# Shifted chunks moved as 112 partitions and a rest, and a residual that travels with the routed rows

**Profiler page.** How to read it: one execution, slowest core, us unless ns; L and a number is a source line. 1 busy time by engine, 2 the same in 40 slices (tenths; PEclk the granted TensorE clock), 3 DMA queues, 4 the chain that set the end, 5 groups by cost and what they waited for, 6 DMA issues and landing times. The chain is left out here.

```text
span 1925.4 us, 42434 instructions
## 1 busy us (share of the span) xinstructions
PE 1585.1 (82%) x13842; PEld 1029.5 (53%) x13842; DVE 1379.9 (72%) x2515; ACT 970.8 (50%) x2357; POOL 650.3 (34%) x494
## 2 busy tenths in 40 slices
PE   4599989999999999999853933699999999976193
PEld 3233333333333333333543833699999999976083
DVE  6789988998998998999260331488888988975222
ACT  4167777777777777777620211144444444432020
POOL 5400000000000000000034421487988888842632
PEclk9689999999999999999956967799999999996597
DMA  3200000000000000000082120011112111105323
GB/s 111 92 19 19 17 13 19 19 19 18 14 18 20 19 19 15 16 19 11 1 277 75 39 55 20 36 39 50 44 44 54 44 44 54 44 12 180 131 68 105
DMA packets 88425, 91.93 MB, mean 48 GB/s; under 512 B 11316, under 2 KB 72876, under 8 KB 87988
## 3 DMA queue, kind: packets, MB, share of 16 engines
q1 hardware_dynamic: 84148, 81.17, 14.1%
q0 software_dynamic: 4096, 8.46, 1.2%
HBM read 40.91 MB, written 25.56 MB: 35 GB/s over the span
## 5 line engine op out<-in xcount | busy, mean ns | idle before, releaser
L566 DVE TENSOR_REDUCE chunk_max<-ps_max 128x1 f32<-128x512 f32 (+3 forms) x1280 | 705.2, 605 | 90.2 <-PE ps_max L671 65.9
L615 ACT ACTIVATE probs<-ps_s 128x512 f32<-128x512 f32 (+3 forms) x1280 | 612.6, 535 | 203.3 <-PE ps_s L663 146.4
L1429 POOL TENSOR_TENSOR lane_products<-L,q 128x1024 f32<-128x1024 f32 x176 | 411.2, 2373 | 156.4 <-DMA L<-ident_rows 105.2
L644 PE MATMUL ps_s<-Qs,Ks 50*128 50x512 bf16 (+3 forms) x1280 | 376.2, 353 | 29.6 <-DVE chunk_max L566 12.5
L654 PE MATMUL ps_max<-Ks,Qs 48*128 48x512 bf16 (+3 forms) x1280 | 384.8, 360 | 13.4 <-POOL a_ident L508 10.6
L717 PE MATMUL ps_o<-probs,Vp 128*32 128x512 f32 (+3 forms) x2560 | 344.1, 564 | 3.5 <-ACT probs L615 0.4
L644 PEld LDWEIGHTS ps_s<-Qs,Ks 50*128 50x128 bf16 x1280 | 109.5, 93 | 373.4 <-DVE chunk_max L566 314.3
L523 POOL TENSOR_TENSOR A_b<-A_newton,b_tile 128x128 f32<-128x128 f32 x32 | 14.6, 457 | 799.7 <-ACT A_newton L618 799.7
L1478 DVE TENSOR_TENSOR weighted<-exp_scores,psV_s 128x2048 f32<-128x2048 f32 x88 | 197.0, 2280 | 0.0
L1571 PE MATMUL psZT<-ident,weighted 128*128 128x128 f32 x1408 | 165.6, 273 | 1.8 <-DVE weighted L1478 1.8
L1571 PEld LDWEIGHTS psZT<-ident,weighted 128*128 128x128 f32 x1408 | 156.4, 140 | 2.0 <-DVE weighted L1478 2.0
(11 more groups left out here) (223 smaller groups left out, 2233.8 us busy)
## 6 DMA issues: line engine op xcount, KB each, us to landing
m_w<-in_L_ffn_w_dram SPq DMA_DIRECT2D x32, 512.0 KB, 7.1
Qs<-q_parts SPq DMA_DIRECT2D x192, 32.0 KB
Ks<-k_parts SPq DMA_DIRECT2D x192, 32.0 KB
dispatched<-m_blank SPq DMA_DIRECT2D x2, 2080.0 KB
m_blank<-dispatched SPq DMA_DIRECT2D x16, 260.0 KB, 2.7
routed<-m_blank SPq DMA_DIRECT2D x2, 2048.0 KB
L<-q SPq DMA_DIRECT2D x8, 448.0 KB
q_parts<-parts SPq DMA_DIRECT2D x8, 384.0 KB, 2.5
```

The source lines that it names most:

```text
L566: nc.vector.tensor_reduce(out, scores[:, 0:w], axis=AX.X, op=ALU.max).then_inc(max_reduced, 1)
L615: nc.scalar.activation(dst, ps_s[(k + r) % R][:, q0:], ACT.Exp, scale=SCALE).then_inc(exp_done, 1)
L644: last = nc.tensor.matmul(ps_s[(k + r) % R][:, q0:], K[r][rows, kt * P:(kt + 1) * P], Q[r][rows, g * QW + q0:(g + 1) * QW], start=True, st ...
L1429: return nc.gpsimd.tensor_tensor(out[:, l].rearrange("p (j m) d -> p j m d", m=LA), c.L[ch][:, :, l * LW:(l + 1) * LW].unsqueeze(2).broadc ...
```

**Old kernel.**

| what | value |
|---|---|
| time, median of 3 runs | 1928.16 us (1927.15 to 1929.35) |
| time of the profiled execution | 1927.46 us |
| its span in the trace | 1925.4 us |
| busy: PE / DVE / ACT / POOL | 1585.1 / 1379.9 / 970.8 / 650.3 us |
| lane products (L1429, POOL) | 176 of 2373 ns, 411.2 us; idle before them 156.4 us |
| DMA | 91.93 MB, mean 48 GB/s |

**Computes.**

```python
x = x + attention(_layernorm(x))           # 16 heads of width 8, causal
x = x + ffn(_layernorm(x))                 # 16 experts, top 1, 256 slots each
x = x + scan_layer(_layernorm(x))
x = x + ffn(_layernorm(x))

def scan_layer(x):
    q, v = x @ W_up.T, x @ W_v.T
    d = 1
    while d < T:                           # d = 1, 2, 4 .. 1024: 11 steps
        ident = broadcast(identity, (B, d, C))
        shifted = concatenate([ident, q[:, :-d]], axis=1)
        q = combine(shifted, q, W)         # attention over 4 lanes, RMS norm, + shifted
        d *= 2
    return q * v @ W_proj.T

def ffn(x):                                # a token beyond its expert's 256 slots gets 0
    gate = softmax(x @ Wg); idx = argmax(gate)
    expert_out = relu(dispatched @ w1) @ w2
    return expert_out[idx, slot] * (gate[idx] * valid)
```

**Modification.** Each chunk's shifted copy is now four DMAs instead of three. For shifts under 128 the move of P - shift partitions is split into one of a multiple of 16 partitions (112 for shifts 1 to 8, then 48, 48 and 32) and one of the rest. The first step's copies are issued in the inputs stage, each as soon as its chunk of q is written. In the expert layers a dispatched row holds 258 floats: the normalised token (written there by VectorE itself, so ScalarE's copy of it is gone), its number and gate, and the un-normalised token, which GpSimd copies in. The expert's result is gate * y + that residual, and it is scattered into a tensor of N rows that DMAs have filled with X; slots without a token have a row number over N - 1, which the bounds check drops. So the next stage loads X from `routed` and adds nothing, and the second expert layer writes the output itself; `final_sum` is gone.

```diff
-ROW = D + 2
+ROW = D + 2 + D
 # moe, SyncE
                     sp.dma_start(dispatched[0:N, :].rearrange("(p j) w -> p j w", j=J), blank[:]).then_inc(blanked, 16)
-                    sp.dma_start(routed[0:N, :].rearrange("(p j) w -> p j w", j=J), blank[:, :, 0:D])\
-                      .then_inc(blanked, 16)
+                    for ch in range(4):
+                        tokens = slice(ch * J // 4, (ch + 1) * J // 4)
+                        sp.dma_start(routed.rearrange("(j p) d -> p j d", p=P)[:, tokens, :], X[:, tokens, :])\
+                          .then_inc(filled, 16)
 # moe, GpSimd
-            pool.wait_ge(blanked, 32)
             for half in range(2):
-                pool.wait_ge(rows_copied, (half + 1) * NCH // 2)
+                tiles = slice(half * JH, (half + 1) * JH)
+                nc.gpsimd.tensor_copy(rows[:, tiles, D + 2:], X[:, tiles, :]).then_inc(x_copied, 1)
+            pool.wait_ge(blanked, 16)
+            for half in range(2):
+                pool.wait_ge(xs_ready, (half + 1) * JH)
+                pool.wait_ge(x_copied, half + 1)
                 pool.wait_ge(slots_ready, 3 * (half + 1))
...
+            pool.wait_ge(filled, 64)
...
-                    pool.indirect_dma_start(routed, bass.IndirectOffsetOnAxis(ap=to_row[e % 2][:, s:s + 1], axis=0),
-                                            y[e % 2][:, s, :], None).then_inc(y_sent[e % 2], 16)
+                    row_of = bass.IndirectOffsetOnAxis(ap=to_row[e % 2][:, s:s + 1], axis=0)
+                    sent = pool.indirect_dma_start(routed, row_of, y[e % 2][:, s, :], None, bounds_check=N - 1,
+                                                   oob_is_err=False)
+                    sent.then_inc(y_sent[e % 2], 16)
 # moe, VectorE
-                        nc.vector.tensor_scalar(xs[ch % 4][:, i, :], X[:, j, :], mean[:, j:j + 1], rstd[:, j:j + 1],
+                        nc.vector.tensor_scalar(rows[:, j, 0:D], X[:, j, :], mean[:, j:j + 1], rstd[:, j:j + 1],
...
-                    nc.vector.tensor_scalar(y[u][:, s, :], psY[u][:, s * D:(s + 1) * D],
-                                            d_sb[:, e * S2 + s, D + 1:D + 2], None, ALU.mult).then_inc(y_done, 1)
+                    own, gate = d_sb[:, e * S2 + s, :], d_sb[:, e * S2 + s, D + 1:D + 2]
+                    gated = nc.vector.scalar_tensor_tensor(out=y[u][:, s, :], in0=psY[u][:, s * D:(s + 1) * D],
+                                                           scalar=gate, in1=own[:, D + 2:], op0=ALU.mult, op1=ALU.add)
+                    gated.then_inc(y_done, 1)
 # moe, ScalarE
-                nc.scalar.activation(rows[:, ch * TC:(ch + 1) * TC, 0:D], xs[ch % 4][:], ACT.Copy)\
-                  .then_inc(rows_copied, 1)
 # scan_tensors: the semaphores of the shifted copies live as long as the scan's tensors
+    sem = stage_semaphores(nc, cx, "scan_tensors_")
+    c.l_loaded = [sem(f"l_loaded{ch}") for ch in range(SC)]
...
+def shift_in(sp, c, ch, shift):
+    left, own = c.L[ch], c.q[:, ch]
+    first = ch % (SC // B) == 0
+    before = None if first else c.q[:, ch - 1]
+    if shift < P:
+        n = P - shift
+        wide = n - n % 16 if n % 16 else n // 32 * 16
+        moves = [(left[shift:shift + wide], own[:wide]), (left[shift + wide:], own[wide:n]),
+                 (left[:shift, 1:], own[P - shift:, :CW - 1]),
+                 (left[:shift, 0], c.ident_rows[:shift] if first else before[P - shift:, CW - 1])]
+    else:
...
+    for to, source in moves:
+        sp.dma_start(to, source).then_inc(c.l_loaded[ch], 16)
 # scan_inputs, SyncE
-            for ch in range(SC):
-                sp.dma_start(c.L[ch][:], token_rows(routed, ch)).then_inc(loaded[ch], 16)
             for m, w in enumerate((W_up, W_v, W_proj)):
                 sp.dma_start(W_nat[:, m, :], w).then_inc(w_loaded, 16)
+            for ch in range(SC):
+                sp.dma_start(c.X2[:, ch], token_rows(routed, ch)).then_inc(loaded[ch], 16)
...
-        @block.gpsimd
-        def _(pool):
             for ch in range(SC):
-                pool.wait_ge(loaded[ch], 16)
-                nc.gpsimd.tensor_tensor(c.X2[:, ch], c.X2[:, ch], c.L[ch][:], ALU.add).then_inc(summed, 1)
+                sp.wait_ge(q_copied, ch + 1)
+                shift_in(sp, c, ch, SHIFTS[0])
 # scan, SyncE
-                if shift < P:
-                    moves = [(left[shift:], own[:P - shift]), (left[:shift, 1:], own[P - shift:, :CW - 1]),
-                             (left[:shift, 0], c.ident_rows[:shift] if first else before[P - shift:, CW - 1])]
...
-            for ch in range(SC):
-                shift_in(ch, SHIFTS[0])
             for s in range(NS - 1):
                 for ch in range(SC):
                     sp.wait_ge(x_new, s * SC + ch + 1)
-                    shift_in(ch, SHIFTS[s + 1])
+                    shift_in(sp, c, ch, SHIFTS[s + 1])
 # hybrid_layer
-        moe(nc, c, "m1", Wg, w1, w2, dispatched[1], routed[1])
-        final_sum(nc, c, routed[1][0:N, :], out)
+        moe(nc, c, "m1", Wg, w1, w2, dispatched[1], out)
```

More of the change, by code:

```diff
@@ L868, in moe @@
         mean, var, std, rstd = (sb(n, [P, J]) for n in ("mean", "var", "std", "rstd"))
-        xs = [sb(f"xs{k}", [P, TC, D]) for k in range(4)]
         xsT = [sb(f"xsT{u}", [P, TC * P]) for u in range(2)]
@@ L903, in moe @@
         xs_in_psum, xsT_copied, logits_in_psum = (sem(n) for n in ("xs_in_psum", "xsT_copied", "logits_in_psum"))
-        xs_ready, rows_copied, exp_done, counts_in_psum, counted = (
-            sem(n) for n in ("xs_ready", "rows_copied", "exp_done", "counts_in_psum", "counted"))
+        xs_ready, x_copied, exp_done, counts_in_psum, counted = (
+            sem(n) for n in ("xs_ready", "x_copied", "exp_done", "counts_in_psum", "counted"))
         slots_ready, scattered = sem("slots_ready"), sem("scattered")
@@ L910, in moe @@
         y_sent = [sem(f"y_sent{u}") for u in range(2)]
+        filled = sem("filled")
         block = cx.enter_context(nc.Block())
@@ L981, in normalise @@
                 for ch in range(half * NCH // 2, (half + 1) * NCH // 2):
-                    if ch >= 4:
-                        dve.wait_ge(xs_in_psum, ch - 3)
-                        dve.wait_ge(rows_copied, ch - 3)
                     for i in range(TC):
                         j = ch * TC + i
-                        nc.vector.tensor_scalar(xs[ch % 4][:, i, :], X[:, j, :], mean[:, j:j + 1], rstd[:, j:j + 1],
+                        nc.vector.tensor_scalar(rows[:, j, 0:D], X[:, j, :], mean[:, j:j + 1], rstd[:, j:j + 1],
                                                 ALU.subtract, ALU.mult).then_inc(xs_ready, 1)
@@ L1103, in turn_tokens @@
                 for i in range(TC):
-                    last = nc.tensor.transpose(psH[ch % 2][:, i * P:(i + 1) * P], xs[ch % 4][:, i, :], c.ident[:])
+                    last = nc.tensor.transpose(psH[ch % 2][:, i * P:(i + 1) * P], rows[:, ch * TC + i, 0:D], c.ident[:])
                 last.then_inc(xs_in_psum, 1)
@@ L1182 @@
 RMS_EPS = 1e-8
+SHIFT_MOVES = 4
 def scan_tensors(nc, cx, c):
@@ L1196, in scan_tensors @@
     c.UT = [sb(f"UT{u}", [P, CW * P]) for u in range(2)]
+    sem = stage_semaphores(nc, cx, "scan_tensors_")
+    c.l_loaded = [sem(f"l_loaded{ch}") for ch in range(SC)]
 def token_rows(t, ch):
     return t.rearrange("(c j p) d -> p c j d", c=SC, j=CW)[:, bass.ds(ch, 1), :, :].rearrange("p c j d -> p (c j) d")
+def shift_in(sp, c, ch, shift):
[9 more added lines that the diff above has]
+    else:
+        n = shift // P
+        moves = []
+        for rows in (slice(0, P // 2), slice(P // 2, P)):
+            source = c.ident_rows[rows].unsqueeze(1).broadcast_to([P // 2, n, D])
+            source = source if first else before[rows, CW - n:]
+            if n < CW:
+                moves += [(left[rows, n:], own[rows, :CW - n]), (left[rows, :n], source)]
+            else:
+                moves += [(left[rows, :n // 2], source[:, :n // 2]), (left[rows, n // 2:], source[:, n // 2:])]
+    assert len(moves) == SHIFT_MOVES
+    for to, source in moves:
+        sp.dma_start(to, source).then_inc(c.l_loaded[ch], 16)
 def scan_inputs(nc, c, routed, W_up, W_v, W_proj, identity):
@@ L1224, in scan_inputs @@
         w_loaded, identity_loaded = sem("w_loaded"), sem("identity_loaded")
-        summed, stats, stat_steps, std_done, rstd_done = (
-            sem(n) for n in ("summed", "stats", "stat_steps", "std_done", "rstd_done"))
+        stats, stat_steps, std_done, rstd_done = (
+            sem(n) for n in ("stats", "stat_steps", "std_done", "rstd_done"))
         wT_in_psum, wT_copied = sem("wT_in_psum"), sem("wT_copied")
@@ L1254, in _ @@
             for ch in range(SC):
-                dve.wait_ge(summed, ch + 1)
+                dve.wait_ge(loaded[ch], 16)
                 for j in range(CW):
@@ L1363, in scan @@
         scores = psS[:, P:2 * P].rearrange("p (r m) -> p r m", m=LA)
-        l_loaded = [sem(f"l_loaded{ch}") for ch in range(SC)]
```

(13 more changed lines are left out.)

**Predicted.** The prediction took the scan's start, its inputs stage and the tail behind the last expert to set the end. Terms of -50, -3, -4, -18 and +5 us summed to -70 us, giving 1858 us, range 1843 to 1879 us.

**Outcome.** Run time went down by 3.1%.

The changed kernel takes 1868.32 us (median of 4 runs, 1867.34 to 1869.23) against 1927.85 us of the kernel before beside it: a ratio of 0.969, 95% interval 0.9678 to 0.9701, or 59.5 us less. The profiled execution took 1867.34 us, with a span of 1865.6 us.

The account below looks back on a forecast made before the run.

Parts of the forecast that it names:

- The start of the scan: First scan step: shifted copies land before the scan opens, so the fourth turn starts near 1198 us instead of 1248.19, -50 us.
- the split of the copies for shifts 2 and 4: Later steps of the scan: dividing these shifted copies may give some 3 us more.
- the flow of 11.09 us a turn: Scan once turns flow: the pipeline behind GpSimd, itself 9.4 us, sets the pace, so a faster copy gains little.
- The inputs stage: Stage preparing the scan's inputs: additions of 9.23 us vanish, but X is loaded behind the weights, about -4 us.
- The tail: Behind the last expert's last scatter: loads, sums, stores and part of the barrier before them go, -18 us.
- The expert layers: Wider rows to blank, scatter and read back, a residual operand and one more barrier: estimated +5 us, mostly hidden.
- The way to a slower kernel: Expert layers: bounds-checked scatters pace the experts; 2 x 32 at 1.3 us more cost 83 us; slower by over 0.2%: chance 0.02.
- The half of the change about the residual: Inputs stage -4 us, tail -18 us, wider rows, residual operand and barrier +5 us: the prediction's 17 us.

**Why the prediction came within its range, and which of its terms were wrong.**

The forecast was 1858 us, 1843 to 1879; measured were 1868.32 us.

**The main cause.** The kernel became faster because a shifted copy of 127 partitions, which took about 20 us, became one of 112 and one of 15, which together with two small moves are there in under 5 us. With the copies put back into one move, and everything else of the change kept, the kernel took 1925.89 us, against 1868.32 us with the split. With the split kept and the first copies issued at the scan's start as before, it took 1873.39 us. So the split carries the gain. The 58 us between the two (1925.89 - 1868.32) include what an early issue of slow copies costs, as they hold back the barrier ahead of the scan; issuing early is worth at most 5 us, and those only with the split. The Trainium skill, "DMA: Bandwidth & Descriptors", section "Why a DMA increments its semaphore by 16 and not by 1", says that a DMA runs on the largest number of engines, up to 16, that divides its slowest dimension, so that 127 partitions go through one engine and a multiple of 16 through all. By that rule the split is what must count, 124 partitions go through 4 engines and 126 through 14, and the traces agree. The scan of the kernel before moves 127, 126 and 124 partitions at shifts 1, 2 and 4, each in one move, and the profile gives the busy share of the 16 DMA engines meanwhile:

| largest moves of the copy | first issue to first use | DMA share | GB/s |
|---|---|---|---|
| 127 partitions in one (before) | 1188.59 - 1165.52 = 23.07 us | 0.06 | 26 |
| 124 in one (before) | 1305.58 - 1294.27 = 11.31 us | 0.24 | 65 |
| 126 in one (before) | 1276.38 - 1272.09 = 4.29 us | 0.80 | 260 |
| 112 and 15 (split, issued late) | 1174.08 - 1169.35 = 4.73 us | 0.61 | 178 |

A share of 0.06 is what one busy engine of 16 makes, and 0.24 what four make; the profile does not name the engines. Since 126 partitions in one move are as fast as the split, it is the partition count that tells and not the number of moves. The lines of the kernel before, timeline and then windows, and the window of the split issued late:

```profile
1272.09 1.49 SPq L1418 DMA_DIRECT2D L<-q  x2
...
1276.38 9.37 POOL L1429 TENSOR_TENSOR lane_products<-L,q 128x1024 f32<-128x1024 f32 x4 [0.29 <-DMA L<-ident_rows]
...
1294.27 1.29 SPq L1418 DMA_DIRECT2D L<-q  x2
...
1305.58 9.32 POOL L1429 TENSOR_TENSOR lane_products<-L,q 128x1024 f32<-128x1024 f32 x4 [8.82 <-DMA L<-ident_rows]
```

```profile
core 0: us, PE busy (x) PEld busy (x) DVE busy (x) ACT busy (x) POOL busy (x), PEclk, DMA share, GB/s
1170.00:1185.00 15.00, 0.00 (x0) 0.00 (x0) 0.00 (x0) 0.00 (x0) 0.00 (x0) 0.50 0.06 26
1273.50:1275.50 2.00, 2.00 (x21) 2.00 (x20) 1.73 (x2) 1.31 (x7) 2.00 (x2) 1.00 0.80 260
1296.00:1302.00 6.00, 6.00 (x54) 5.77 (x53) 6.00 (x5) 3.87 (x13) 0.77 (x1) 1.00 0.24 65
```

```profile
1170.50:1173.50 3.00, 0.00 (x0) 0.00 (x0) 0.00 (x0) 0.14 (x1) 0.00 (x0) 0.62 0.61 178
```

**The start of the scan: right, with some luck in the sum.** It was forecast that the scan's fourth turn (a turn is one chunk in one step) would come 50 us earlier, that the split of the copies for shifts 2 and 4 would give some 3 us more, and that the flow of 11.09 us a turn would not change. The two stretches around the scan's start became 60.3 us shorter, of which 6.5 us belong to the stage that prepares the inputs; the 53.8 us left match the 53, and the pace after is again 11.09 us. But all of it was there by the fourth turn: four turns back to back reached it 27.65 us after the first, where 30 to 33 were forecast. The 3 us of the later shifts do not show beside the kernel before, which needed 443.57 us from the fourth turn to the 44th against 443.67 now: it made up for its waits at shift 4 (8.82, 4.00 and 3.14 us) with turns back to back. So a term that was 4 us too small stands for one that came to nothing. The forecast led the gain back to the copies having landed before the scan opens; they had, but that part is worth 3.5 us of stage time. It had named the faster move as a condition, and the condition carried the gain.

**The inputs stage: right, a little small.** Forecast -4 us for GpSimd's additions that vanish; measured 6.5 us, all of it there when the first chunk of q is begun (22.4 us into the stage instead of 28.95).

**The tail: right, a little large.** Forecast -18 us for loads, sums and stores behind the last scatter; from the last scatter's issue to the end it is 8.50 us instead of 24.94, so -16.4 us. Between the scan's last turn and the second expert layer 1.78 us were lost; the added barrier shows as 0.4 us of them (VectorE waits 1.37 us there instead of 0.96), and why the scan's last turns took the rest was not tried.

**The expert layers: the step that failed.** Wider rows, a residual operand and one barrier were put at +5 us, "mostly hidden". The two layers became 6.92 and 10.38 us longer, 17.3 us together. What the runs show of it:

- Ahead of the first scatter each layer lost 4.3 us. GpSimd's two copies of the residual, 1.9 us each, start together with VectorE's normalising, and the first two of those operations then lasted 1.81 and 1.92 us instead of 0.34. With the copies held back until the 32 tiles are normalised the longest fell to 347 ns, the first scatter came 3.06 and 3.05 us earlier, and the kernel took 1863.91 us. The Trainium skill, "SBUF — State Buffer", section "Who interferes with whom", says that VectorE in a two-port mode and GpSimd share a pair of ports, and that whichever comes second is blocked for the whole of the other's instruction; the trace agrees, with waits as long as the copies, though it does not show VectorE's mode. The other 1.3 us lie beside the longer blanking (6.98 us instead of 3.56): VectorE's normalising starts 9.62 us into the layer instead of 8.33, after a wait of 0.91 us for the last of GpSimd's preparing operations, which stand behind the blanking. A shorter blanking was not tried.
- Reading the rows back takes longer before the first expert starts: 3.57 us from issue to first use instead of 2.57 in the first layer, 3.81 instead of 2.65 in the second.
- From the first result scatter to the last, the experts took 60.3 to 61.1 us in four layers of the kernels with rows of 130 floats, and 61.6 to 64.9 in eight layers of those with 258. The scatter itself went from 957 to 984 ns of GpSimd's time, which is 0.9 us for 32. How the rest divides between the bounds check, the residual operand and the landing of the scatters was not tried.

**The way to a slower kernel** that was named, bounds-checked scatters at 1.3 us more each, did not come: each is 0.03 us longer on GpSimd.

The likeliest time was missed by 10 us mainly because of the expert layers: their 17.3 us are 12 us more than allowed for. The half of the change about the residual, additions and final sum included, was forecast at 17 us and was worth 7 to 10: with the four-move copies and their early issue alone, on the old expert layers and final sum, the kernel took 1878.28 us, against 1868.32 us with the whole change and 1930.06 us of the kernel before beside it.

**What to carry to other kernels.**

Look at the partition count of each DMA on the critical path: cut one that the traces show to be slow (here 127, and less so 124, but not 126) into a multiple of 16 and a rest before anything is moved earlier, as the early issue of the undivided copies only held the queue and with it the next barrier. Work put on GpSimd in its idle time was not free where VectorE's chain ran on the critical path at that moment; try holding it back until that chain has passed, which gave 3 us a layer here.

**What the runs showed of the hardware that was not expected.**

- Issuing took as long as the queue was behind: with undivided copies, issued early, the issues of SyncE filled 1156.65 to 1225.81 us, and ScalarE sat idle for 57.93 us at the barrier behind them, although that barrier waits for the issues and not for the data. With divided copies an issue took 0.6 us in the median and 1.0 at most.
- In the kernel before, a copy of 126 partitions in one move was in use 4.29 us after its issue, one of 124 after 11.31 and one of 127 after 23.07, at DMA shares of 0.80, 0.24 and 0.06.
- A GpSimd copy of 128x2048 fp32 (1.9 us) stretched a VectorE operation of 0.34 us to 1.81 or 1.92 us when the two began together, twice per layer.
- An indirect scatter of rows of 258 floats cost GpSimd nearly what one of 130 floats did (a median of 968 against 958 ns); the greater width showed in the blanking and in the reading back.
